# A graph network kernel on one core: SyncE's order in the self stage, and zero stores moved from pass zero to the last pass

## The chip, the core and the metric

The kernel runs on one core of a Trainium2 chip. Five engines work side by side, each through its own list of instructions, and meet through semaphores: TensorE (PE in the profile), VectorE (DVE), ScalarE (ACT), GpSimd (POOL) and SyncE (SP), which only issues DMAs here. ScalarE and GpSimd issue DMAs too. The metric is device time in microseconds (us) of one execution; less is better.

## What is computed

Two layers over a graph of 50,000 nodes with 64 features and 50,000 edges that are sorted by their target `dst`:

```
def step(h, _):                                   # first layer, ten times
    msgs = h[edge_src] * edge_weight[:, None]
    agg = segment_sum(msgs, edge_dst, N_NODES)
    return (1.0 - ALPHA) * agg + ALPHA * x, None
x = layernorm(x + h_after_ten_steps)

h_nodes  = mlp(x, self_layers)                    # second layer
messages = mlp(concat(x[s], e), msg_layers)       # s, r: every edge both ways
aggr     = segment_sum(messages, r, N_NODES)
x = layernorm(x + mlp(h_nodes + eps * h_nodes + aggr, node_layers))
```

An `mlp` is two times: product, bias, relu, layer norm with gain and bias.

## The kernel before

Edges lie on 128 partitions with 392 columns each. The work runs in stages, one after the other.

**Ten passes of the first layer.** Pass zero gathers rows of the input for 14 groups of 28 columns (`gather_first`, L682), scales and sums them along the edges (`scan_chunk`, L1167), and stores the running sums and the gathered rows. Beside it VectorE and TensorE work out tables of row numbers. Passes one to nine (in all ten passes; the last one, s = 9, is the tenth and is called the last pass here) gather the sums of the pass before (L689) and do the same. GpSimd issues one gather of 128 rows per column, 392 in a pass. A pass ends in `end_of_pass` (L699): GpSimd waits until all sums are stored, adds a carry of each partition to the table with an indirect DMA, and waits for it before the next pass gathers. In passes two to eight ScalarE loads and stores tiles for a second sum (`load_step`, `store_step`, L843 to L852); in the last pass it masks the sums (L875) and SyncE stores what it masked.

In pass zero ScalarE also copies the input (L820), issues 28 stores of zeros to the two add tables `aggr_src` (L832, 896 KB each, two per group), and loads tables for the row numbers (L815).

**Message stage.** 98 rounds of edges through the message network. GpSimd adds the messages to the two tables of zeros (L757); its first two adds wait for `zeroed`, the count of the zero stores.

**Self stage.** 49 rounds r of eight nodes per partition, in two sets of buffers b = r mod 2. The rounds are written out for the first nine and then looped two at a time, and every engine runs them in its own order:

- SyncE (`self_round`, L557 to L574) loads the row numbers `e_idx` (L560) and the nodes' x into `e_agg` (L563), stores the normalised rows `e_x` of round r-1 (L567), stores the gathered message sums of round r (`node_sums`, L570), and stores the self network's result of round r-6 (L574). Each of these has a wait ahead of it.
- GpSimd (`self_gathers`, L777) issues eight gathers per round into `e_got`. It waits for `e_idx`, for VectorE to have read the same buffer two rounds ago, and for the store of the message sums out of it.
- VectorE (`self_round`) adds `e_agg` and the gathered rows (`node_rows_x`, L1497), normalises them (L1308 to L1324), and does the elementwise half of the self network for rounds r-4 and r-5 in between (L1331 to L1391; the last of them the bias, right behind L1497).
- TensorE transposes the rows of round r-2 (L1731) and multiplies them (L1743, L1750, L1757); ScalarE does squares, roots and relus between.

**Node stage.** 49 rounds of the last network with the final layer norm, which read what the stages before stored.

The order on each engine is the order of the code. All tiles of the self stage lie in one large buffer, `xw`, so a row of the profile shows them by that name: `xw<-totals,e_idx` is the gather into `e_got`, `xw<-xp` the load of `e_agg`, `x<-xw` the store of `e_x`, `late<-sums` a mask of the last pass.

Of the kernel before, what the change touches and what calls it, by code (L numbers as in the profile page):

```python
# [7 lines left out]
D = 64  # L8
DE = 32
H = 128  # L10
P = 128
T = 392
# [4 lines left out]
U = 28  # L17
# [15 lines left out]
Q = 4  # L33
ROUNDS = T // Q
NROUNDS = ROUNDS // 2
# [3 lines left out]
NS = 2  # L39
# [15 lines left out]
def build_program(nc, A, out):  # L55
# [3 lines left out]
    OFF = bass.IndirectOffsetOnAxis  # L59
# [43 lines left out]
    with ctx:  # L103
# [220 lines left out]
        def live(x, total):  # L324

            return not isinstance(x, int) or 0 <= x < total

        def later(x, by):

            return not isinstance(x, int) or x >= by  # L330
# [47 lines left out]
        def nodes(r):  # L378

            return ds(NS * Q * r, NS * Q)  # L380
# [8 lines left out]
        def _(sp):  # L389
# [166 lines left out]
            def self_round(r, b):  # L556
                if live(r, NROUNDS):  # L557
                    if later(r, 2):
                        sp.wait_ge(e_gathered[b], 8 * NS * Q * (r - b))
                    sp.dma_start(e_idx[b][:, :], line(first_of)[:, nodes(r)]).then_inc(e_idx_loaded[b], 16)  # L560
                    if later(r, 2):
                        sp.wait_ge(ln_step, LN * (ROUNDS + r - 2) + 1)
                    sp.dma_start(e_agg[b], xp_g[:, nodes(r), :]).then_inc(self_loaded[b], 16)  # L563
                y = r - 1
                if live(y, NROUNDS):
                    sp.wait_ge(ln_step, LN * (ROUNDS + y + 1))
                    sp.dma_start(x1_g[:, nodes(y), :], e_x[1 - b]).then_inc(x1_stored[1 - b], 16)  # L567
                if live(r, NROUNDS):
                    sp.wait_ge(e_gathered[b], 8 * NS * Q * (r - b + 2))
                    sp.dma_start(nsum_g[:, nodes(r), :], e_got[b][:, :, D:2 * D]).then_inc(sums_kept[b], 16)  # L570
                y = r - 6
                if live(y, NROUNDS):
                    sp.wait_ge(out_ready, SELF[0] + NS * (y + 1))
                    sp.dma_start(self_g[:, nodes(y), :], e_y[b]).then_inc(self_stored[b], 16)  # L574

            rounds(sp, NROUNDS, LEAD_N, S_TAIL, self_round)
            for b in range(2):
# [71 lines left out]
        def _(pool):  # L649
# [54 lines left out]
            def one_pass(table, s):  # L704
                for b in range(2):
                    gather_group(table, s, 0, b)
                with pool.Fori(1, PAIRS) as i:
                    for b in range(2):
                        pool.wait_ge(scanned, T * s + U * (2 * i + b - 1))
                        gather_group(table, s, i, b)  # L710
# [8 lines left out]
            for b in range(2):  # L719
                pool.wait_ge(src_stored[b], 16 * PAIRS)  # L720
            pool.wait_ge(copied, 16 * (5 + 5 + 4))
            end_of_pass(0, run_sums[0][:, :])
            pool.wait_ge(node_rows_written, 32)
            pool.indirect_dma_start(tail_row[:, :], None, node_rows[:, :],
                                    OFF(ap=dst_t[:, T - 1:T], axis=0)).then_inc(tail_got, 16)

            def one_step(s, source, target):
                one_pass(run_sums[source][:, :], s)
                end_of_pass(s, run_sums[target][:, :])

            per_step(pool, one_step)
# [58 lines left out]
        def _(act):  # L790
# [26 lines left out]
            for g in range(GROUPS):  # L817
                for k in range(2 * g, 2 * g + 2):
                    if k < X_PARTS:
                        act.dma_start(xp[k * step:(k + 1) * step, :], A["x"][k * step:(k + 1) * step, :]).then_inc(x_copied, 16)  # L820
                if g == 1:
                    act.wait_ge(prep_ps, 2)
                    nc.scalar.activation(src_hi_t[:, 0:3, :], ps[1][:, 0:3 * P].rearrange("p (k n) -> p k n", n=P), ACT.Copy).then_inc(hi_t_ready, 1)
                    nc.scalar.activation(src_hi_t[0:T - 3 * P, 3, :], ps[1][0:T - 3 * P, 3 * P:4 * P], ACT.Copy).then_inc(hi_t_ready, 1)
                if g >= HIST_GROUPS:
                    act.wait_ge(hi_rows_written, 64)
                    upto = min(LOOK_0 * (g + 1 - HIST_GROUPS) * U // LOOK_SLOT, LOOK_0) // LOOK + 2
                    for c in range(look, upto):
                        load_look(c)
                    look = upto  # L830
                for h in range(2):
                    act.dma_start(agg_g[h][:, g * U:(g + 1) * U, :], zeros[:, :].unsqueeze(1).to_broadcast([P, U, D])).then_inc(zeroed, 16)  # L832
                act.wait_ge(scaled, CHUNKS * (g + 1))
            for c in range(look, LOOKS):
                load_look(c)
# [31 lines left out]
            s = K_STEPS - 1  # L867
            for g in range(GROUPS):
                b = g % 2
                for c in range(CHUNKS):  # L870
                    act.wait_ge(scanned, T * s + U * g + CH * (c + 1))
                    if g >= 2:
                        act.wait_ge(sums_stored[b][c], 16 * (PAIRS * s + g // 2))
                    for t in range(c * CH, (c + 1) * CH):
                        ins = nc.scalar.activation(ends[b][:, t, :], sums[b][:, t, :], ACT.Copy, scale=end9[:, g * U + t:g * U + t + 1])  # L875
                    ins.then_inc(masked, 1)
# [956 lines left out]
```

## Time and profile before

| | |
|---|---|
| median of three runs | 7916.84 us (7915.66 to 7918.96) |
| profiled execution | 7929.32 us, its span 7927.5 us |
| busy in the span: GpSimd | 5317.2 us (67%) |
| VectorE | 4871.5 us (61%) |
| TensorE | 3193.7 us (40%) |
| ScalarE | 1225.5 us (15%) |
| first to last gather of pass zero | 12.2 to 540.1 us |
| of passes one to nine | 569.4 to 5125.2 us |
| of the self stage | 6519.2 to 7301.3 us |

Shares of the span are means over stages with different limits, so they are read by stage. A row of the groups gives the line and the engine, what is written and read, the count, then busy time and mean of one, and behind the next bar the idle time of the engine just ahead of these instructions with what ended it. In a timeline the brackets behind a row hold that idle time. An engine marked with a q (SPq, ACTq) is a DMA being issued. "issue" means that the profile shows nothing that the engine waited for.

### The profile page before, as it was taken

To read this page: it belongs to the slowest core of one execution; us is meant where nothing else is said; L and a number is where in the kernel's file an instruction comes from. 1 tells how busy PE (TensorE), PEld (TensorE's weight loads), DVE (VectorE), ACT (ScalarE), POOL (GpSimd) and SP (SyncE) were. 2 spreads that over 40 slices of the span, in tenths; PEclk is the share of its full clock that TensorE was granted. 3 is DMA by queue.
4 is the path that set the end of the run, shared out by engine and by line. 5 is a ranking of instruction groups with operands and counts; after the bars stand their busy time and mean duration, and the time that the engine had idled before them with its cause. 6 is when DMAs were issued, how large, how long until landed. Compare 5 with 4: busy or idle time off the path is not lost. (4 is left out here: it accounts for less than half of the span.)

```text
span 7927.5 us, 110742 instructions
## 1 busy us (share of the span) xinstructions
PE 3193.7 (40%) x12596; PEld 2280.0 (29%) x12596; DVE 4871.5 (61%) x14883; ACT 1225.5 (15%) x3141; POOL 5317.2 (67%) x5181
## 2 busy tenths in 40 slices
PE   6643201111111111111111121188777765666787
PEld 1110001111111111111111111166666654555676
DVE  8866545445455454554545456588888864555788
ACT  0000000000000000000000012144444432333444
POOL 7767777777777777777777777768888874444000
PEclk7655555555555555555555555566666665555555
DMA  5653233333333333433333422244444433333554
GB/s 164 189 138 66 57 69 82 83 79 84 76 80 86 75 85 76 85 83 78 79 78 83 84 57 53 59 80 78 77 77 77 79 55 91 99 97 90 136 141 116
DMA packets 1240095, 697.94 MB, mean 88 GB/s; under 512 B 836746, under 2 KB 1101930, under 8 KB 1239268
## 3 DMA queue, kind: packets, MB, share of 16 engines
q0 software_dynamic: 215680, 193.40, 17.1%
q1 hardware_dynamic: 576559, 340.12, 14.7%
q10 hardware_dynamic: 447478, 161.13, 8.7%
q14 instruction: 354, 2.90, 0.1%
q8 instruction: 24, 0.39, 0.0%
HBM read 409.09 MB, written 304.10 MB: 90 GB/s over the span
## 5 line engine op out<-in xcount | busy, mean ns | idle before, releaser
L689 POOL DMA_INDIRECT got<-run_sums,idx x3528 | 3385.5, 960 | 1094.5 <-issue 1078.8
L1251 DVE TENSOR_TENSOR got<-got,weight 128x256 f32<-128x256 f32 x882 | 376.1, 426 | 1491.6 <-DMA got<-run_sums,idx 1490.4
L1167 DVE SCALAR_TENSOR_TENSOR sums<-sums,same,got 128x64 f32<-128x64 f32 x3528 | 1007.6, 286 | 396.7 <-DVE got L1253 38.9
L1680 PE MATMUL ps<-first_row_t 128*128 128x64 f32 x784 | 269.9, 448 | 1663.8 <-DVE first_row_t L1146 1661.7
L875 ACT ACTIVATE late<-sums,end 128x64 f32<-128x64 f32 x392 | 104.2, 336 | 4941.5 <-DVE sums L1167 4941.5
L1680 PE MATMUL ps<-late,first_row_t 128*128 128x64 f32 x784 | 270.0, 448 | 1314.8 <-DVE first_row_t L1146 1309.4
L757 POOL DMA_INDIRECT aggr_src<-xw,m_add x392 | 643.4, 1641 | 140.1 <-issue 91.0
L1680 PEld LDWEIGHTS ps<-first_row_t 128*128 128x128 f32 x784 | 196.2, 311 | 1737.4 <-DVE first_row_t L1146 1735.1
L1757 PEld LDWEIGHTS ps<-mean_h,xw 128*128 128x128 f32 x3136 | 608.3, 297 | 146.9 <-issue 146.9
L777 POOL DMA_INDIRECT xw<-totals,e_idx x392 | 374.7, 956 | 410.8 <-DMA e_idx<-first_of 256.7
L1757 PE MATMUL ps<-mean_h,xw 128*128 128x1 f32 x3136 | 616.6, 327 | 0.0
L1680 PEld LDWEIGHTS ps<-late,first_row_t 128*128 128x128 f32 x784 | 196.3, 311 | 1388.5 <-DVE first_row_t L1146 1382.7
L747 POOL DMA_INDIRECT xw<-run_sums,m_src x392 | 448.1, 1143 | 143.5 <-issue 118.0
L682 POOL DMA_INDIRECT got<-in_x,first_row_t x392 | 399.8, 1020 | 136.4 <-issue 117.7
L1253 DVE TENSOR_TENSOR got<-got,xw 128x256 f32<-128x256 f32 x882 | 375.5, 426 | 118.4 <-DVE got L1251 6.7
L785 POOL DMA_DIRECT2D xw<-aggr_src x49 | 42.0, 856 | 525.7 <-DMA xw<-aggr_src 514.9
L1743 PE MATMUL ps<-xw,w_msg 96*128 96x512 f32 x392 | 283.6, 863 | 202.0 <-DVE xw L1349 198.4
L1644 PE MATMUL ps<-row_table,late 128*128 128x392 f16 x392 | 187.9, 479 | 390.1 <-DVE late L1116 383.7
L1154 DVE SCALAR_TENSOR_TENSOR step_sum<-step_sum,step_keep,ps 128x64 f32<-128x64 f32 x784 | 219.4, 280 | 147.8 <-PE ps L1680 84.3
L1750 PE MATMUL ps<-wc_msg,xw 128*128 128x65 f32 x1568 | 231.0, 310 | 64.9 <-ACT xw L905 64.9
L1691 PE MATMUL ps<-ident,src_slot 128*128 128x128 f32 x392 | 103.8, 429 | 376.6 <-DVE src_slot L1226 362.7
L1750 PEld LDWEIGHTS ps<-wc_msg,xw 128*128 128x128 f32 x1568 | 227.7, 230 | 76.6 <-ACT xw L905 76.6
(248 smaller groups left out, 7314.5 us busy)
## 6 DMA issues: line engine op xcount, KB each, us to landing
run_sums<-sums SPq DMA_DIRECT2D x882, 128.0 KB, 2.3
got<-run_sums,idx POOLq DMA_INDIRECT x3528
aggr_src<-zeros ACTq DMA_DIRECT2D x28, 896.0 KB
step_dst<-dst_vals ACTq DMA_DIRECT2D x392, 64.0 KB
late<-dst_vals ACTq DMA_DIRECT2D x392, 64.0 KB
dst_x<-step_sum ACTq DMA_DIRECT2D x784, 32.0 KB
totals<-xw SPq DMA_DIRECT2D x196, 128.0 KB, 2.0
src_x<-got SPq DMA_DIRECT2D x14, 896.0 KB, 6.0
```

Source lines behind the costliest of these rows:

```text
L682: pool.indirect_dma_start(got[g % 2][:, t, :], None, A["x"][:, :], OFF(ap=first_row_t[:, g * U + t:g * U + t + 1], axis=0)).then_inc(gathe ...
L689: pool.indirect_dma_start(got[b][:, t, :], None, table, OFF(ap=idx[b][:, t:t + 1], axis=0)).then_inc(gathered[b][t // CH], 16)
L747: pool.indirect_dma_start(x_in[b][:, t, :], None, run_sums[LAST][:, :], OFF(ap=m_src[b][:, t:t + 1], axis=0)).then_inc(m_got[b], 16)
L757: pool.indirect_dma_start(aggr_src[t % 2][:, :], OFF(ap=m_add[o][:, t:t + 1], axis=0), dsum[o][:, t, :], None, compute_op=ALU.add).then_in ...
L777: pool.indirect_dma_start(e_got[b][:, t, :], None, totals[:, :], OFF(ap=e_idx[b][:, t:t + 1], axis=0)).then_inc(e_gathered[b], 16)
L1167: V.scalar_tensor_tensor(sums[b][:, t, :], prev, same[:, ds(g * U + t, 1)], rows_s[:, t - c * CH, :], ALU.mult, ALU.add).then_inc(scanned, 1)
L1251: V.tensor_tensor(rows_c, rows_c, bc(step_weight[:, at], D), ALU.mult).then_inc(scaled, 1)
L1253: V.tensor_tensor(rows_c, rows_c, xw[:, at, :], ALU.add).then_inc(scaled, 1)
L1680: M(ps_step[h % 2], step_hot[h % 2], step_x[h], start=True, stop=True).then_inc(step_mm, 1)
L1743: M(bank(s, b)[:, :], weights, rows_t, start=True, stop=True).then_inc(h_done, 1)
L1750: M(output(s, b)[:, t, 0:D + 1], ht[b][s][:, t * P:(t + 1) * P], wc[m][:, :], start=True, stop=True)
L1757: ins = M(output(s, b)[:, t, D + 1:D + 2], sq[b][s][:, t * P:(t + 1) * P], mean_h[:, :], start=True, stop=True)
```

## The change

Three edits:

- SyncE's self round: the store of `e_x` is that of round r-2 and stands ahead of the load of `e_agg`, whose own wait goes (the store's wait implies it). The store of message sums is that of round r-1 and stands at the round's end, behind the store of self rows.
- GpSimd's gather of the tail row numbers moves from ahead of pass one to between pass one's last gather and its end.
- ScalarE's 28 zero stores move from pass zero to the last pass, two ahead of each group's masks.

```diff
             def self_round(r, b):
...
                     sp.dma_start(e_idx[b][:, :], line(first_of)[:, nodes(r)]).then_inc(e_idx_loaded[b], 16)
-                    if later(r, 2):
-                        sp.wait_ge(ln_step, LN * (ROUNDS + r - 2) + 1)
-                    sp.dma_start(e_agg[b], xp_g[:, nodes(r), :]).then_inc(self_loaded[b], 16)
-                y = r - 1
+                y = r - 2
                 if live(y, NROUNDS):
                     sp.wait_ge(ln_step, LN * (ROUNDS + y + 1))
-                    sp.dma_start(x1_g[:, nodes(y), :], e_x[1 - b]).then_inc(x1_stored[1 - b], 16)
+                    sp.dma_start(x1_g[:, nodes(y), :], e_x[b]).then_inc(x1_stored[b], 16)
                 if live(r, NROUNDS):
-                    sp.wait_ge(e_gathered[b], 8 * NS * Q * (r - b + 2))
-                    sp.dma_start(nsum_g[:, nodes(r), :], e_got[b][:, :, D:2 * D]).then_inc(sums_kept[b], 16)
+                    sp.dma_start(e_agg[b], xp_g[:, nodes(r), :]).then_inc(self_loaded[b], 16)
                 y = r - 6
                 if live(y, NROUNDS):
                     sp.wait_ge(out_ready, SELF[0] + NS * (y + 1))
                     sp.dma_start(self_g[:, nodes(y), :], e_y[b]).then_inc(self_stored[b], 16)
+                y = r - 1
+                if live(y, NROUNDS):
+                    sp.wait_ge(e_gathered[1 - b], 8 * NS * Q * (y - (1 - b) + 2))
+                    sp.dma_start(nsum_g[:, nodes(y), :], e_got[1 - b][:, :, D:2 * D]).then_inc(sums_kept[1 - b], 16)
...
             end_of_pass(0, run_sums[0][:, :])
-            pool.wait_ge(node_rows_written, 32)
-            pool.indirect_dma_start(tail_row[:, :], None, node_rows[:, :],
-                                    OFF(ap=dst_t[:, T - 1:T], axis=0)).then_inc(tail_got, 16)
...
                 one_pass(run_sums[source][:, :], s)
+                if isinstance(s, int) and s == 1:
+                    pool.wait_ge(node_rows_written, 32)
+                    pool.indirect_dma_start(tail_row[:, :], None, node_rows[:, :],
+                                            OFF(ap=dst_t[:, T - 1:T], axis=0)).then_inc(tail_got, 16)
                 end_of_pass(s, run_sums[target][:, :])
...
-                for h in range(2):
-                    act.dma_start(agg_g[h][:, g * U:(g + 1) * U, :], zeros[:, :].unsqueeze(1).to_broadcast([P, U, D])).then_inc(zeroed, 16)
                 act.wait_ge(scaled, CHUNKS * (g + 1))
...
             s = K_STEPS - 1
             for g in range(GROUPS):
                 b = g % 2
+                for h in range(2):
+                    act.dma_start(agg_g[h][:, g * U:(g + 1) * U, :], zeros[:, :].unsqueeze(1).to_broadcast([P, U, D])).then_inc(zeroed, 16)
```

On SyncE, one round of the self stage before, an odd one, with the semaphore that each DMA waits for in brackets (`e_gathered1` counts the gathers into the odd buffers, `ln_step` VectorE's steps of the layer norm, `out_ready` its finished self rows):

```order
L560 DMA e_idx<-first_of 128x8 [waits e_gathered1]
L563 DMA xw<-xp 128x512 [waits ln_step]
L567 DMA x<-xw 128x512 [waits ln_step]
L570 DMA node_sums<-xw 128x8x64 [waits e_gathered1]
L574 DMA self_out<-xw 128x512 [waits out_ready]
```

The same round after the change:

```order
L560 DMA e_idx<-first_of 128x8 [waits e_gathered1]
L564 DMA x<-xw 128x512 [waits ln_step]
L566 DMA xw<-xp 128x512
L570 DMA self_out<-xw 128x512 [waits out_ready]
L574 DMA node_sums<-xw 128x8x64 [waits e_gathered0]
```

The store of sums has moved to the end and waits for the other buffer, that of the round before; the load of x has gone behind the store of x and has no wait of its own.

On ScalarE, the end of pass eight's edge steps and the beginning of the last pass's masks, before:

```order
L848 TENSOR_LOAD late
L848 ISA x2
L852 ISA
L852 DMA dst_x<-step_sum 128x64
L875 ACTIVATE late<-sums,end 128x64 x392
```

and after the change:

```order
L847 TENSOR_LOAD late
L847 ISA x2
L851 ISA
L851 DMA dst_x<-step_sum 128x64
L870 DMA aggr_src<-zeros 128x28x64 x2
L876 ACTIVATE late<-sums,end 128x64 x28
```

The first pair of zero stores stands directly behind the last store of an edge step, and the 392 masks are cut into groups of 28 with a pair of stores ahead of each.

## Rows read from the trace of the kernel before

**Rows 1.** Groups of instructions, whole span, two lines of the self stage.

```profile
L777 POOL DMA_INDIRECT xw<-totals,e_idx x392 | 374.7, 956 | 410.8 <-DMA e_idx<-first_of 256.7 <-issue 116.2 <-DVE xw L1316 29.9
...
L1497 DVE SCALAR_TENSOR_TENSOR xw<-xw 128x512 f32<-128x512 f32 x49 | 33.9, 692 | 264.1 <-DMA xw<-totals,e_idx 246.8 <-issue 17.3
```

**Rows 2.** Timeline of GpSimd: start, duration, instruction, idle before; first and last gather.

```profile
6903.70 0.95 POOL L777 DMA_INDIRECT xw<-totals,e_idx  x1 [6.10 <-DMA e_idx<-first_of]
...
6912.46 0.94 POOL L777 DMA_INDIRECT xw<-totals,e_idx  x1 [0.30 <-issue]
```

**Rows 3.** Timeline of SyncE, the same round.

```profile
6899.27 0.41 SPq L570 DMA_DIRECT2D node_sums<-xw  x1
...
6900.51 0.35 SPq L560 DMA_DIRECT2D e_idx<-first_of  x1
```

**Rows 4.** Timeline of VectorE: the first use of two rounds' gathered rows.

```profile
6899.47 0.69 DVE L1497 SCALAR_TENSOR_TENSOR xw<-xw 128x512 f32<-128x512 f32 x1 [3.98 <-DMA xw<-totals,e_idx]
...
6915.75 0.69 DVE L1497 SCALAR_TENSOR_TENSOR xw<-xw 128x512 f32<-128x512 f32 x1 [4.46 <-DMA xw<-totals,e_idx]
```

**Rows 5.** Timeline of VectorE, L1497 alone: rounds 0, 1, 4 and 48.

```profile
6530.99 0.69 DVE L1497 SCALAR_TENSOR_TENSOR xw<-xw 128x512 f32<-128x512 f32 x1 [36.16 <-DMA xw<-totals,e_idx]
6546.34 0.69 DVE L1497 SCALAR_TENSOR_TENSOR xw<-xw 128x512 f32<-128x512 f32 x1 [10.53 <-DMA xw<-totals,e_idx]
...
6592.09 0.69 DVE L1497 SCALAR_TENSOR_TENSOR xw<-xw 128x512 f32<-128x512 f32 x1 [6.76 <-DMA xw<-totals,e_idx]
...
7304.21 0.69 DVE L1497 SCALAR_TENSOR_TENSOR xw<-xw 128x512 f32<-128x512 f32 x1 [4.04 <-DMA xw<-totals,e_idx]
```

**Rows 6.** Gathers: all of pass zero, its stretch 300 to 535 us, the last pass.

```profile
L682 POOL DMA_INDIRECT got<-in_x,first_row_t x392 | 399.8, 1020 | 136.4 <-issue 117.7
...
L682 POOL DMA_INDIRECT got<-in_x,first_row_t x184 | 180.0, 978 | 56.1 <-issue 56.1
...
L689 POOL DMA_INDIRECT got<-run_sums,idx x379 | 364.9, 963 | 115.5 <-issue 112.2 <-DVE sums L1167 3.4
```

**Rows 7.** Timeline of TensorE, matmuls of one round, merged.

```profile
6903.94 3.68 PE L1750 MATMUL ps<-wc_self,xw 128*128 128x65 f32 x16 [3.06 <-ACT xw L905]
6909.82 2.46 PE L1743 MATMUL ps<-xw,w_self 64*128 64x512 f32 x4 [2.21 <-DVE xw L1349]
6912.21 3.57 PE L1757 MATMUL ps<-mean_h,xw 128*128 128x1 f32 x16
6915.65 1.09 PE L1731 MATMUL ps<-ident,xw 128*128 128x128 f32 x4
```

**Rows 8.** Groups of VectorE between 6650 and 7290 us, 40 rounds.

```profile
L1497 DVE SCALAR_TENSOR_TENSOR xw<-xw 128x512 f32<-128x512 f32 x40 | 27.7, 692 | 174.4 <-DMA xw<-totals,e_idx 169.8 <-issue 4.6
```

**Rows 9.** Timeline of all engines, from pass zero to pass one.

```profile
542.34 8.53 ACTq L832 DMA_DIRECT2D aggr_src<-zeros  x2
...
542.99 8.40 SPq L433 DMA_DIRECT2D run_sums<-sums  x7
...
557.15 1.62 POOL L699 DMA_INDIRECT run_sums<-carry,fix_row  x1 [16.05 <-issue]
...
568.13 1.00 POOL L724 DMA_INDIRECT tail_row<-node_rows,dst_t  x1 [9.36 <-DMA run_sums<-carry,fix_row]
569.44 0.95 POOL L689 DMA_INDIRECT got<-run_sums,idx  x1 [0.31 <-issue]
```

**Rows 10.** Timeline of GpSimd, from pass one to pass two.

```profile
1072.78 1.62 POOL L699 DMA_INDIRECT run_sums<-carry,fix_row  x1 [6.94 <-issue]
1077.06 0.99 POOL L689 DMA_INDIRECT got<-run_sums,idx  x1 [2.65 <-issue]
```

**Rows 11.** Timeline of all engines, from pass eight to the last pass.

```profile
4608.69 11.20 ACTq L852 DMA_DIRECT2D dst_x<-step_sum  x5
...
4625.64 1.62 POOL L699 DMA_INDIRECT run_sums<-carry,fix_row  x1 [7.41 <-issue]
...
4629.74 0.98 POOL L689 DMA_INDIRECT got<-run_sums,idx  x1 [2.48 <-DMA run_sums<-carry,fix_row]
```

**Rows 12.** Timeline of ScalarE, the first pair of zero stores.

```profile
45.91 33.08 ACTq L832 DMA_DIRECT2D aggr_src<-zeros  x2
```

## The prediction

> **What bounds the kernel now.** I read the groups of instructions first, to see which engine waits for what and how much of it. Two groups stand out in the self stage (49 rounds): GpSimd's gathers of sums (L777) sit idle 410.8 us, 256.7 of it until a DMA of row numbers lands, and VectorE's first use of the gathered rows (L1497) sits idle 264.1 us, 246.8 of it until the gathers land [rows 1]. The two waits take turns, so I read one round on four engines. GpSimd issues eight gathers, 6903.70 to 6912.46, one per 1.25 us, and had waited 6.10 us before the first [rows 2]. SyncE issues the store of the previous sums at 6899.27, the moment those gathers have landed, and the next row numbers only behind it, at 6900.51; GpSimd starts 3.19 us later [rows 3]. VectorE takes the rows at 6915.75, having waited 4.46 us, 16.28 us after it took the round before [rows 4]. That is a closed ring of one round: gathers land, sums stored and numbers loaded, gathers issued (8 x 1.25 = 10.0 us), landing. No engine is full in it. First to last round it takes (7304.21 - 6530.99) / 48 = 16.11 us a round [rows 5].
>
> The ten passes are another matter: there GpSimd gathers without a break (963 to 978 ns and a gap of 0.30 us each [rows 2, 6]), so only what lies between two passes or stretches a gather counts.
>
> **The change part by part.**
>
> *Self stage.* SyncE's instructions stay 49 of each kind; four waits per round turn into four others. Round r now loads its row numbers after a wait for the gathers of round r-2, which are long done, and stores the sums of r-1 at its end. So the numbers of a round land while GpSimd gathers the round before. I go through what is now queued behind each wait. The load of x (e_agg) stands behind the store of normalised row r-2, which VectorE finishes one whole round ahead of needing e_agg: covered by that round. The row numbers of r+1 stand behind the store of self rows (waits for the bias of VectorE's round r-1) and the store of sums r-1. VectorE's bias comes right behind L1497, so it is done 2 x 0.69 = 1.4 us after L1497 began; then SyncE needs about the 1.24 us it now needs from sums to numbers, GpSimd the 3.19 us, and from the first gather to L1497 it is 6915.75 - 6903.70 = 12.05 us. Sum 17.9 us [rows 2, 3, 4]. But this ring spans two rounds (two buffers), so it asks for only 8.9 us a round. GpSimd alone asks for 10.0 plus one gap of 0.30, so 10.3 us.
>
> What is late next is VectorE: its round without the L1497 wait is 16.28 - 4.46 = 11.82 us. That still contains its waits for ScalarE, which hang on VectorE's own row sums and so move with it. TensorE's four groups of a round are 3.68 + 2.46 + 3.57 + 1.09 = 10.8 us [rows 7], under 11.82. So VectorE bounds at 11.8, GpSimd and TensorE close behind.
>
> The gain: 264.1 us of L1497 waits, less 36.16 for the stage's first round, which stays, is 227.9 [rows 1, 5]. In the first four intervals the pipe is still filling, VectorE has little to do, and GpSimd's 10.3 us is the floor: they take 6592.09 - 6530.99 = 61.1 now and 4 x 10.3 = 41.2 then, a gain of 19.9, where their four waits (10.53 us the first, 6.76 the last) add up to 36.8. So 227.9 - 36.8 + 19.9 = **-211 us**. Bounds: the middle of the stage has 174.4 us of wait in 40 rounds, 4.36 each [rows 8], so 44 rounds give 191.8 where my remainder gives 191.1; a quarter of a us more or less per round is 12 us either way.
>
> *Zero stores, out of pass zero.* While GpSimd and VectorE are busy in pass zero the 28 stores cost nothing but a stretch of gathers: 978 ns against 963 ns in the last pass, which has none [rows 6]. Their harm is at the boundary into pass one. The last pair is issued at 542.34, seven stores of sums then need 8.40 us to issue, the carry goes out at 557.15 after 16.05 us of idle, and the next gather starts 12.29 us after it, a row gather between [rows 9]. At an ordinary boundary the idle is 6.94 us and the next gather starts 4.28 us after the carry [rows 10]. The difference is 9.1 + 8.0 = 17.1 us. It includes the moved row gather (568.13 to 569.44, 1.31 us), which now lies in the 6.94 us that GpSimd waits after pass one's gathers, so it is free there (1.31 us if that cover were gone). A store of source rows and two table loads share the queues at this boundary and stay, so I take -15 us, between -8 and -17.
>
> *Zero stores, into the last pass.* Three costs. First, ScalarE is done with the edge steps at 4608.69 + 11.20 = 4619.9, so the first pair goes out there, 5.7 us ahead of the carry of pass eight at 4625.64 [rows 11]. That is the collision of pass zero again, at another boundary. Nothing at all would be the lower bound; the upper one is the 25.8 us from a pair's issue to the next gather chain in pass zero (568.13 - 542.34), counted from 4619.9: 4645.7 against 4629.74, 16 us. Only 256 KB of sums are in flight here instead of the source rows, tables and seven stores, so I take the middle, +8. Second, the stretch of gathers: the last pass is GpSimd's too, so (978 - 963) x 392 = +6, and pass zero gives back about 160 x 15 ns = -2.4 where GpSimd is its bound. Net +3.5, from 0 to (1020 - 963) x 392 = 22 by the mean of all of pass zero [rows 6]. Third, ScalarE's issue of a pair ahead of its masks: 8.53 us [rows 9] against a group of 28 x 1.26 = 35 us, and the masks have the rest of the group to catch up; nothing. Only if a pair took the 33.08 us of the first one [rows 12] would the masks be late. The last pair is out a group ahead of the pass's end, so that boundary is clear.
>
> A rule of the Trainium skill speaks against this part ("DMA: Bandwidth & Descriptors", "Issuing engines are not separate DMA queues"): transfers from any engine's queue run on the same 16 DMA engines and interleave, so a transfer that is moved is not a transfer saved. By it alone the move gains nothing, which would put the sum 15 us higher at one boundary. The stretch from 963 to 978 ns agrees with it.
>
> *Sum.* -211 - 15 + 8 + 3.5 = -214.5 us. The profiled execution takes 7929.32 us and would take 7715; it lies 12.5 us above the median of the runs, 7916.84, from which the same sum gives **7702 us**.
>
> **The rivals.**
>
> *TensorE holds the round.* If its wait for VectorE's scaling (2.21 us, [rows 7]) stays beside its 10.8 us, a round is 13.0, and 44 x (13.0 - 11.82) = +52: 7754 us. For it: TensorE would be busy over nine tenths of the round. Against: its other wait, 3.06 us for ScalarE, hangs on the late rows and goes with them. Chance 0.15.
>
> *Zeros hold the gathers.* If in the last pass each pair keeps the gathers from landing for the 8.53 us that its issue takes, 14 pairs cost 119 us: 7702 + 119 = 7821 us. The rule above (the Trainium skill, same page and section) is what it would rest on. Against: in pass zero the same pairs stood beside gathers that slowed by 15 ns. Chance 0.04.
>
> *Nothing changes.* GpSimd waits for something else that also follows on the previous gathers, the round stays 16.1, and -3.5 is left of the whole: 7913 us. For it: three other conditions stand ahead of a gather. Against: each belongs to round r-2. Chance 0.03.
>
> *Slower.* The ring of 17.9 us closes over one round instead of two: the next numbers sit behind the bias, the store of self rows and the store of sums, so that SyncE stays a round behind. Then a round costs 17.9 - 16.1 = 1.8 us more, 48 x 1.8 = +86 - 3.5: 7999 us. It decides at a ring that takes over 16.1 us per round. Against: SyncE waits nowhere for the gathers of the round that GpSimd works on. Chance 0.03.
>
> **How the numbers follow.** The forecast has 0.75. A measurement of this kernel tells about 0.2% (16 us) from no change. Faster: 0.75 + 0.15 + 0.04 = 0.94. Same: 0.03. Slower: 0.03. The low end: 12 from the round, 2 at the first boundary, 8 at the second, 3.5 of stretch, so 7676. The high end by the same terms is 12 + 7 + 8 + 18 = 45 above, 7747; the TensorE case adds a little to reach 7754, so I take 7760, which leaves out 0.10 above and a thin tail below.
>
> **What would show it.** Right: L1497 starts about 11.8 us apart with hardly any wait, L777 waits for VectorE or the issue and no longer for e_idx; the first gather of pass one follows the carry of pass zero by about 4 us; the boundary into the last pass is some 8 us longer than in the profile of before; the mean of a gather in the last pass is about 978 ns. Wrong: L1497 still waits several us per round (SyncE or the store of sums has taken the place of the numbers), rounds of 13 us with TensorE never idle, or gathers in the last pass of over a us.

## The result, and the profile after

The changed kernel takes 7703.08 us (median; 7700.24 to 7708.8), the kernel before beside it 7917.9 (7915.66 to 7921.6): a ratio of 0.9729, 95% interval 0.9712 to 0.9746. The forecast was 7702, its range 7676 to 7760. From L724 on most lines of the new file have a number one higher (ScalarE's between the two places of the zero stores one lower): L1498 is what was L1497, L778 what was L777.

The profiled execution takes 7700.24 us, its span 7698.4 against 7927.5. The two lines of the self stage in the groups of the whole span, to be held against [rows 1]:

```profile
L778 POOL DMA_INDIRECT xw<-totals,e_idx x392 | 433.1, 1105 | 133.6 <-issue 116.3 <-DVE xw L1321 10.5 <-DMA e_idx<-first_of 4.0
...
L1498 DVE SCALAR_TENSOR_TENSOR xw<-xw 128x512 f32<-128x512 f32 x49 | 33.8, 689 | 52.6 <-DMA xw<-totals,e_idx 52.5
```

The wait for row numbers has shrunk from 256.7 to 4.0 us, and VectorE's wait at the gathered rows from 264.1 to 52.6. But a gather's mean has risen from 956 to 1105 ns. VectorE's timeline at that line, rounds 0, 1, 2 and 48 (before: [rows 5]):

```profile
6518.88 0.69 DVE L1498 SCALAR_TENSOR_TENSOR xw<-xw 128x512 f32<-128x512 f32 x1 [35.43 <-DMA xw<-totals,e_idx]
6529.14 0.69 DVE L1498 SCALAR_TENSOR_TENSOR xw<-xw 128x512 f32<-128x512 f32 x1 [5.45 <-DMA xw<-totals,e_idx]
6539.44 0.69 DVE L1498 SCALAR_TENSOR_TENSOR xw<-xw 128x512 f32<-128x512 f32 x1 [5.49 <-DMA xw<-totals,e_idx]
...
7075.99 0.69 DVE L1498 SCALAR_TENSOR_TENSOR xw<-xw 128x512 f32<-128x512 f32 x1
```

First to last round: 557.1 us, 11.61 a round, against 773.2 and 16.11. That is 216.1 us less. The two boundaries are next, one timeline of the changed kernel (before: [rows 9, 11]):

```profile
542.06 0.95 POOL L682 DMA_INDIRECT got<-in_x,first_row_t  x1 [0.30 <-issue]
...
553.65 1.62 POOL L699 DMA_INDIRECT run_sums<-carry,fix_row  x1 [10.64 <-issue]
555.29 0.38 SPq L477 DMA_DIRECT2D step_edges<-step_i  x1
...
557.74 1.00 POOL L689 DMA_INDIRECT got<-run_sums,idx  x1 [2.47 <-DMA run_sums<-carry,fix_row]
...
4602.86 4.00 ACTq L870 DMA_DIRECT2D aggr_src<-zeros  x2
...
4610.18 1.62 POOL L699 DMA_INDIRECT run_sums<-carry,fix_row  x1 [9.00 <-issue]
4614.70 0.98 POOL L689 DMA_INDIRECT got<-run_sums,idx  x1 [2.90 <-DMA run_sums<-carry,fix_row]
```

From the last gather of pass zero to the first of pass one it is 15.7 us, where it was 569.44 - 540.15 = 29.3. At the other end 9.00 us of idle and 4.52 from carry to gather stand for 7.41 and 4.10, 2.0 us more. So 216.1 + 13.6 - 2.0 = 227.7 of the 229.1 us between the two spans have a place. The medians differ by 214.8 only: the profiled run before lay 11.4 us above this median of 7917.9, the one after 2.8 below its own, and the experiments show that most of the 13.6 us is no lasting gain.

One round of the changed kernel, from the timeline of all engines (weight loads left out):

```profile
6805.13 0.69 DVE L1355 TENSOR_TENSOR xw<-xw,c_self 128x512 f32<-128x512 f32 x1
6805.20 1.43 POOL L778 DMA_INDIRECT xw<-totals,e_idx  x1 [0.30 <-issue]
6805.73 0.69 DVE L1498 SCALAR_TENSOR_TENSOR xw<-xw 128x512 f32<-128x512 f32 x1
...
6806.33 0.69 DVE L1392 TENSOR_TENSOR xw<-xw,beta_self 128x512 f32<-128x512 f32 x1
...
6806.93 0.94 POOL L778 DMA_INDIRECT xw<-totals,e_idx  x1 [0.30 <-issue]
6806.93 0.68 DVE L1309 TENSOR_REDUCE xw<-xw 128x8 f32<-128x512 f32 x1
...
6808.12 0.68 DVE L1313 SCALAR_TENSOR_TENSOR xw<-xw 128x512 f32<-128x512 f32 x1
6808.18 2.05 POOL L778 DMA_INDIRECT xw<-totals,e_idx  x1 [0.30 <-issue]
6808.56 0.36 SPq L560 DMA_DIRECT2D e_idx<-first_of  x1
6808.72 0.69 DVE L1365 SCALAR_TENSOR_TENSOR xw<-xw 128x512 f32<-128x512 f32 x1
6808.93 0.63 ACT L882 ACTIVATE xw<-xw 128x512 f32<-128x512 f32 x1 [2.39 <-DVE xw L1313]
6809.47 1.25 ACT L906 ACTIVATE xw<-ps,cols_self 128x512 f32<-128x512 f32 x2
6809.59 0.69 DVE L1317 TENSOR_REDUCE xw<-xw 128x8 f32<-128x512 f32 x1 [0.18 <-ACT xw L882]
...
6810.60 1.14 ACT L911 ACTIVATE xw<-xw 128x512 f32<-128x512 f32 x2
...
6811.64 0.29 ACT L888 ACTIVATE xw<-xw,eps_out 128x8 f32<-128x8 f32 x1
...
6811.97 0.20 DVE L1321 RECIPROCAL xw<-xw 128x8 f32<-128x8 f32 x1 [1.69 <-ACT xw L888]
6812.35 0.23 ACT L917 ACTIVATE xw<-ps 128x4 f32<-128x4 f32 x2
...
6812.55 0.26 DVE L1332 SCALAR_TENSOR_TENSOR xw<-xw,ps 128x4 f32<-128x4 f32 x2 [0.38 <-ACT xw L917]
6812.76 0.69 DVE L1325 TENSOR_TENSOR xw<-xw 128x512 f32<-128x512 f32 x1
6813.03 1.25 POOL L778 DMA_INDIRECT xw<-totals,e_idx  x1 [0.30 <-issue]
...
6816.02 2.47 PE L1744 MATMUL ps<-xw,w_self 64*128 64x512 f32 x4 [1.51 <-DVE xw L1350]
...
6817.41 0.69 DVE L1498 SCALAR_TENSOR_TENSOR xw<-xw 128x512 f32<-128x512 f32 x1
```

Three things are to be seen. L1498 comes without a wait, so the gathers are in time. VectorE now waits inside its round, 1.69 us for ScalarE's root L888: its sums L1317 are done at 6810.28, but ScalarE takes the relus and squares of the hidden layer (L906, L911) first. And some gathers are long, 1.25 to 2.05 us, where a quiet one is 0.94.

### The profile page after: what moved, and what is told of

Same layout as the page of the kernel before. It is cut to its first block and busy times, and to the rows that moved or that the text cites. A ratio compares the mean times of both kernels' runs of the same rounds, so it can differ in the third digit from the quotient of the medians.

```text
span 7698.4 us, 110702 instructions
## 1 busy us (share of the span) xinstructions
PE 3200.8 (42%) x12596; PEld 2294.9 (30%) x12596; DVE 4867.1 (63%) x14883; ACT 1226.9 (16%) x3141; POOL 5372.3 (70%) x5181
## 5 line engine op out<-in xcount | busy, mean ns | idle before, releaser
L778 POOL DMA_INDIRECT xw<-totals,e_idx x392 | 433.1, 1105 | 133.6 <-issue 116.3
L1645 PE MATMUL ps<-row_table,late 128*128 128x392 f16 x392 | 191.1, 488 | 373.9 <-DVE late L1117 367.4
```

Source lines behind the costliest of these rows:

```text
L778: pool.indirect_dma_start(e_got[b][:, t, :], None, totals[:, :], OFF(ap=e_idx[b][:, t:t + 1], axis=0)).then_inc(e_gathered[b], 16)
```

## The experiments

**The three edits apart.** The kernel before with SyncE's self round alone, the first piece of the diff shown with the change:

> The kernel before with the edit of SyncE's self round alone. By the prediction's ring: about 7918 - 211 = 7707 us; by the profile of after, where the stage took 216 us less, 7702 us. If part of the gain came from the moved zero stores (a rival: emptier DMA queues in the self stage), it would be well above 7710.

Measured: 7700.7 us, ratio 0.9725 (0.9712 to 0.9738). L1497 runs from 6523.4 to 7081.1, 11.62 us a round. This edit is the whole gain.

With the zero stores alone, its last two pieces:

> The kernel before with the zero stores moved to the last pass alone. By the prediction: the boundary into pass one 15 us shorter, of which the row gather's 1.3 us is not part here, the boundary into the last pass 8 us longer, 3.5 us of stretch: 7918 - 13.7 + 8 + 3.5, so 7916 us. By the profile of after, where the boundary into the last pass took 2 us more and gathers there did not stretch: about 7918 - 12 + 2 = 7908 us. By the rival that the same bytes cost the same anywhere: 7918 us.

Measured: 7915.29 us beside 7916.75, ratio 0.9999 (0.999 to 1.0008). No net gain. Its timeline at the first boundary tells why:

```profile
552.36 1.62 POOL L699 DMA_INDIRECT run_sums<-carry,fix_row  x1 [10.79 <-issue]
553.50 0.38 SPq L477 DMA_DIRECT2D step_edges<-step_i  x1
553.94 0.55 SPq L477 DMA_DIRECT2D step_nodes<-step_j  x1
554.54 0.58 SPq L478 DMA_DIRECT2D step_at<-step_ij  x1
565.64 1.00 POOL L724 DMA_INDIRECT tail_row<-node_rows,dst_t  x1 [11.66 <-DMA run_sums<-carry,fix_row]
```

The idle before the carry has fallen from 16.05 to 10.79 us, but the carry lands as late as ever, 11.66 us against 9.36 [rows 9], with no zeros near it. The rule of the Trainium skill that the prediction weighed ("DMA: Bandwidth & Descriptors", "Issuing engines are not separate DMA queues") says that transfers started by any engine run on the same 16 DMA engines and interleave; the prediction drew from it that a transfer moved is not a transfer saved. The net of 0.9999 agrees with that.

With the tail gather alone, the two pieces between:

> The kernel before with the one row gather moved behind pass one's gathers alone. The prediction prices it at 1.3 us where it stood and at nothing where it goes: 7917 us, which a measurement can't tell from 7918; in the trace the first gather of pass one should follow the carry by about 11 us instead of 12.3. If the gather held something else up, 7919 us or more.

Measured: 7915.08 us, ratio 0.9999 (0.999 to 1.0008). It changes nothing that can be measured.

**The last pair alone.** All zeros stay in pass zero of the kernel before, and the last pair goes out one group earlier:

```diff
-                for h in range(2):
-                    act.dma_start(agg_g[h][:, g * U:(g + 1) * U, :], zeros...
+                for z in range(GROUPS)[g:g + 1 + (g == GROUPS - 2)] if g < GROUPS - 1 else ():
+                    for h in range(2):
+                        act.dma_start(agg_g[h][:, z * U:(z + 1) * U, :], zeros...
```

> The kernel before, with only the last pair of zero stores issued one group earlier; all 28 stay in pass zero. If the harm of the zeros is the collision of the last pair with the end of pass zero, as the prediction has it, the carry of pass zero goes out about 5 us earlier and lands in 3 us instead of 10: 7918 - 12 = 7906 us, the whole gain of the move. If it is the sum of all 28 stores in pass zero, nothing changes: 7918 us.

Measured: 7905.43 us, ratio 0.9988 (0.9979 to 0.9997): about 11 us less by the medians, where moving all of them gave 1.5, though the two intervals overlap. The idle before the carry is 10.81 us here too; the landing still takes 10.25. So the expected 7906 us came out without the half of its reason that was the landing. What the zeros cost at this boundary is the last pair's 5 us of idle: in the trace the boundary is 4.4 us shorter (24.9 us between the gathers on its two sides, against 29.3), and what makes the rest of the 11 us is not shown.

**SyncE's two edits apart.** The normalised rows stored a round later and the load of x behind them, while the sums are still stored in their own round (behind the self rows):

```diff
-                y = r - 1
+                y = r - 2
...
-                if live(r, NROUNDS):
-                    sp.wait_ge(e_gathered[b], ...)
-                    sp.dma_start(nsum_g[:, nodes(r), :], e_got[b]...
...
+                if live(r, NROUNDS):
+                    sp.wait_ge(e_gathered[b], ...)
+                    sp.dma_start(nsum_g[:, nodes(r), :], e_got[b]...
```

> The kernel before; in SyncE's self round the store of normalised rows is that of round r-2 and stands ahead of the load of x as in the change, but the store of sums stays that of round r, at the round's end. By the prediction the store of sums is what held the numbers: the ring of 16.1 us stays, 7918 us. If the store of normalised rows had held SyncE up, a round of about 12 us and 7720 us.

Measured: 7906.08 us, ratio 0.9986 (0.9977 to 0.9996). L1496 from 6518.5 to 7278.6, 15.84 us a round. The ring of gathers, sums and numbers stays: in its timeline the sums are stored at 6911.67, the next numbers loaded behind them at 6912.24, and GpSimd starts 3.13 us later.

The store of sums alone a round later and at the end, the normalised rows as before:

```diff
-                if live(r, NROUNDS):
-                    sp.wait_ge(e_gathered[b], ...)
-                    sp.dma_start(nsum_g[:, nodes(r), :], e_got[b]...
...
+                y = r - 1
+                if live(y, NROUNDS):
+                    sp.wait_ge(e_gathered[1 - b], ...)
+                    sp.dma_start(nsum_g[:, nodes(y), :], e_got[1 - b]...
```

> The kernel before; only the store of sums is moved, to that of round r-1 at the round's end; the store of normalised rows stays that of round r-1. The numbers of r+1 then stand behind the scaling of rows r-1, 7.7 us after L1497 of r-1: 7.7 + 1.5 for SyncE + 3.2 + 12.05 = 24.5 us over two rounds, 12.2 us a round, just above VectorE's 11.8: 7918 - 48 x 3.9 = 7731 us. If the store of normalised rows did not matter at all, the whole gain: 7702 us.

Measured: 7811.87 us, ratio 0.9867 (0.985 to 0.9883); 13.90 us a round. The expectation missed by 81 us. A timeline of this kernel shows what holds it:

```profile
6800.33 0.69 DVE L1498 SCALAR_TENSOR_TENSOR xw<-xw 128x512 f32<-128x512 f32 x1 [1.42 <-DMA xw<-totals,e_idx]
...
6808.09 0.36 SPq L567 DMA_DIRECT2D x<-xw  x1
...
6808.74 0.36 SPq L571 DMA_DIRECT2D self_out<-xw  x1
6809.19 0.39 SPq L575 DMA_DIRECT2D node_sums<-xw  x1
...
6810.13 0.36 SPq L560 DMA_DIRECT2D e_idx<-first_of  x1
...
6814.71 0.94 POOL L778 DMA_INDIRECT xw<-totals,e_idx  x1 [3.00 <-DMA e_idx<-first_of]
...
6828.79 0.72 DVE L1498 SCALAR_TENSOR_TENSOR xw<-xw 128x512 f32<-128x512 f32 x1 [1.92 <-DMA xw<-totals,e_idx]
```

The store of rows (L567) waits until VectorE has normalised the newest round, 7.8 us after L1498; the first gather starts 4.6 us after the issue of the numbers behind it, where it took 3.19 before [rows 2, 3], and from there it is 14.1 us to L1498, not 12.05. Over two rounds that is 28.5 us, 14.2 a round. This is the forecast's ring over two rounds with another wait in it; the changed kernel escapes it because its store of rows asks only for round r-2. Each edit alone leaves a ring through the gathers; with both, L1498 no longer waits for them.

**What bounds the round now.** The sums of the changed kernel stored twice, to see whether transfers beside the gathers stretch them:

```diff
                     sp.dma_start(nsum_g[:, nodes(y), :], e_got[1 - b]...
+                    sp.dma_start(grid(node_sums_again)[:, nodes(y), :], e_got[1 - b]...
...
```

GpSimd then waits for both stores before it fills the buffer again.

> The changed kernel; each store of sums is made twice, the second to a table that nothing reads. The profile of after has gathers of 1.1 us instead of 0.95 us, the longest ones beside SyncE's stores, so that GpSimd's round is 8 x 1.405 = 11.2 us of 11.6. If a store beside the gathers stretches them by about 1 us per round, GpSimd comes to 12.3 us and takes the bound: + 48 x 0.7 = +34, about 7737 us. If the stretch has another cause, the round stays: 7703 us.

Measured: 7709.23 us, ratio 0.9738 (0.9722 to 0.9755). The mean of a gather is 1066 ns, as in the run with SyncE's edit alone (1066) and below the 1105 of the changed kernel's profile. The bytes of that store don't stretch the gathers.

ScalarE's root L888 put ahead of the squares of the hidden layer:

```diff
                 hidden(SELF, m, b)
-                squares(SELF, m, b)
                 if live(r, NROUNDS):
                     row_dev(ROUNDS + r + 1)
+                squares(SELF, m, b)
                 u_squares(SELF, m - 2, b)
```

> The changed kernel; ScalarE takes the root of the row variances ahead of the squares of the hidden layer in its self round, so that VectorE waits about 0.7 us instead of 1.69 us for it. If VectorE bounds the stage, as the prediction has it, a round is 10.6 us: 7703 - 47 = 7656 us. If GpSimd bounds it (11.2 us), a round is 11.2: 7703 - 18 = 7685 us. If TensorE does (10.8 us and a wait of 1.55 for VectorE that stays), no gain: 7703 us.

Measured: 7701.17 us, ratio 0.9727 (0.971 to 0.9743), no gain. In VectorE's timeline the wait has only moved down ScalarE's queue, from L1321 to L1332:

```profile
6812.71 0.20 DVE L1321 RECIPROCAL xw<-xw 128x8 f32<-128x8 f32 x1 [0.66 <-ACT xw L888]
6814.33 0.26 DVE L1332 SCALAR_TENSOR_TENSOR xw<-xw,ps 128x4 f32<-128x4 f32 x2 [1.42 <-ACT xw L917]
```

So the whole order was changed: behind the row squares come the squares of u, the mean squares and the root, then the relus; the hidden squares go behind the next round's roots:

```diff
-                mlp_first(SELF, m, b)
+                transposed_rows(SELF, m)
+                u_dev(SELF, m - 3)
+                hidden_dev(SELF, m - 2)
+                squares(SELF, m - 1, 1 - b)
+                relu(SELF, m - 2, b)
                 if live(r, NROUNDS):
                     row_squares(ROUNDS + r + 1, e_x[b])
-                hidden(SELF, m, b)
-                squares(SELF, m, b)
+                u_squares(SELF, m - 2, b)
+                mean_squares(SELF, m - 1, 1 - b)
                 if live(r, NROUNDS):
                     row_dev(ROUNDS + r + 1)
-                u_squares(SELF, m - 2, b)
+                hidden(SELF, m, b)
```

> The changed kernel with ScalarE's self round in another order, nothing added or left out. Now a round is the mean squares (L917), the copy of the transposed rows, the roots, relu, the row squares (L882), the relus of the hidden layer and their squares, the root for the rows (L888), the squares of u (L934); in the new order the row squares are followed by the squares of u, the mean squares and the root for the rows at once, then the relus of the hidden layer, and their squares come behind the roots of the next round. In the trace of the changed kernel VectorE waits 1.69 us per round for L888 and 0.38 for L917, both behind 2.4 us of relus and squares of the hidden layer that VectorE doesn't need, while TensorE needs 10.6 us of a round of 11.61 and GpSimd 10.3 to 11.2. Theory that the ring VectorE - ScalarE sets the round (in-order ScalarE, not the load of an engine): the two waits shrink together to about 0.8 us, the round falls to what TensorE or GpSimd asks, 10.7 to 11.2 us, 7703 - 48 x (0.4 to 0.9) = 7660 to 7684 us, and L1498 waits for the gathers here and there. Rival, GpSimd's gathers set the round at 11.6: 7703, with the wait at L1498. Rival, VectorE's own work sets it: 7703, with the wait moved to another of its lines, as when only L888 was moved ahead.

Measured: 7686.38 us, ratio 0.9698 (0.9683 to 0.9713); that interval just touches the one of the changed kernel. In the trace the round is (7069.9 - 6524.3) / 48 = 11.37 us, and VectorE waits for other things. The gathers and VectorE's use of them in the groups of the whole span of this kernel:

```profile
L778 POOL DMA_INDIRECT xw<-totals,e_idx x392 | 429.2, 1095 | 128.7 <-issue 121.7 <-DMA totals<-carry,fix_half 2.5 <-DVE xw L1329 2.1
...
L1502 DVE SCALAR_TENSOR_TENSOR xw<-xw 128x512 f32<-128x512 f32 x49 | 33.9, 692 | 115.6 <-DMA xw<-totals,e_idx 109.6 <-issue 5.9
```

And VectorE's waits of one of its rounds, from the timeline:

```profile
6807.55 0.69 DVE L1502 SCALAR_TENSOR_TENSOR xw<-xw 128x512 f32<-128x512 f32 x1 [1.74 <-DMA xw<-totals,e_idx]
...
6812.62 0.20 DVE L1325 RECIPROCAL xw<-xw 128x8 f32<-128x8 f32 x1 [0.45 <-ACT xw L888]
6812.74 0.25 DVE L1336 SCALAR_TENSOR_TENSOR xw<-xw,ps 128x4 f32<-128x4 f32 x2
```

Of 1.69 + 0.38 us of waiting for ScalarE 0.45 is left, and the gathers are late again, by 1.74 us. GpSimd's gathers and the idle time ahead of them, nearly all of it the gaps of issue, come to (429.2 + 128.7) / 49 = 11.39 us a round, which is the whole round. Five profiles without this order have rounds of 11.61 to 11.70 us, the two with it (the other is that of the last run below) 11.37 and 11.41. So ScalarE's order set the round at 11.61, and GpSimd sets it at 11.37.

**What stretches the gathers.** In the kernel with that order GpSimd copies the row numbers itself, and SyncE loads none:

```diff
-                    sp.dma_start(e_idx[b][:, :], line(first_of)[:, nodes(r)])...
...
+                nc.gpsimd.tensor_copy(e_idx[b][:, :], first_of_t[:, nodes(r)]).then_inc(e_idx_loaded[b], 16)
```

> The kernel with ScalarE's new order, and in it no load of row numbers by SyncE: they lie in on-chip memory since pass zero (first_of_t), so GpSimd copies the eight columns of a round into e_idx itself, ahead of its gathers. Nothing is left out. With ScalarE's new order alone the round is 11.37 us, VectorE waits at its first use for the gathers (115.6 us in the stage against 52.6), and a gather takes 1110 ns on average where a quiet one takes 944: one or two gathers of a round take 1.4 to 2.0 us, and they begin within half a us of the load of row numbers. Theory that this load stretches them: the mean falls to 0.95 to 1.0 us, GpSimd's round to 8 x 1.25 to 1.3 plus the copy, 10.5 to 10.9, where TensorE's 10.6 is next: 48 x 0.45 to 0.8 = 22 to 38 us less, 7686 - 30 = 7656 (7648 to 7664). Rival, the stores of sums or of self rows stretch them: the mean stays 1.1 us, and the copy with its waits adds 0.2 to 0.5 us to each round of the engine that is the bound, 7696 to 7710. Rival, VectorE's own load sets the round: 7686.

Measured: 7720.44 us, ratio 0.974 (0.9724 to 0.9756), 34 us more than with the order alone. The gathers and the copy in the groups of the whole span:

```profile
L777 POOL DMA_INDIRECT xw<-totals,e_idx x392 | 416.5, 1063 | 156.0 <-issue 110.0 <-POOL e_idx L770 45.8 <-DMA node_sums<-xw 0.3
...
L770 POOL COPY e_idx<-first_of_t 128x8 int32 (+1 forms) x49 | 15.6, 319 | 1.9 <-DMA totals<-carry,fix_half 1.8
```

The mean is still 1063 ns, so the load isn't the cause. The copy with the wait for it costs GpSimd (15.6 + 45.8) / 49 = 1.25 us a round and the round grows to 12.03: GpSimd is the bound there.

What stretches them is in the rows of the round of the changed kernel shown above, as far as times can show it. A gather that begins while VectorE runs an operation with two inputs in on-chip memory takes longer by what is left of that operation, less 0.12 us. The gather at 6805.20: L1355 ends at 6805.82, 0.94 + 0.62 - 0.12 = 1.44, measured 1.43. At 6813.03: L1325 ends at 6813.45, 0.94 + 0.42 - 0.12 = 1.24, measured 1.25. At 6808.18 two such follow each other, L1313 and L1365, to 6809.41: 0.94 + 1.23 - 0.12 = 2.05, measured 2.05. The one at 6806.93 begins with 0.09 us of L1392 left, stands beside a reduction of one input after that, and takes 0.94. Between 6700 and 6900 us the trace has 139 gathers; 44 take over 1.0 us, and all 44 begin inside such an operation. For 30 the sum comes out with the end of that operation, for 14 with the end of the one right behind it, each within 0.02 us; what decides between the two is open. Of the 95 others 19 begin inside one, each with less than 0.1 us of it left. The trace of before shows why its gathers were short: between 6650 and 7290 us only 10 of 315 are long, and 33 begin 0.01 to 0.04 us after the start of such an operation (32 of them of L1381) and take 0.94 us, so a gather that starts together with the operation is not held. The Trainium skill has the rule ("SBUF — State Buffer", "Who interferes with whom"): a VectorE instruction with two inputs in SBUF contends with a GpSimd instruction that reads SBUF, and the one that was issued first goes through. These rows agree with it, if what the gather reads there is its row numbers. No run took VectorE's second input away, so the cause rests on this match in time, in place of two transfers that were tried and are not it.

**The late landing.** SyncE's three stores of the step tables behind the carry (L477, L478) put off to pass one's second group, their loads to the third:

```diff
-                    sp.wait_ge(weights_step, 4)
-                    for table, t in ((step_edges, step_i), (step_nodes, step_j)):
...
                     for g in range(GROUPS):
+                        if g == 1:
+                            sp.wait_ge(weights_step, 4)
+                            for table, t in ((step_edges, step_i), (step_nodes, step_j)):
...
+                        if g == 2:
+                            sp.wait_ge(steps_kept, 16 * 4)
```

> The changed kernel, but SyncE's three stores of the step tables (4 bytes per element, scattered) go out behind the second group of pass one instead of right behind the carry of pass zero, and the two loads of them a group later. Theory that those stores share the DMA engines with the carry and delay its landing: the first gather of pass one starts about 3 to 4 us after the carry in place of 10 to 14, the boundary is 7.5 us shorter, about 7696 us. Rival, the carry lands late for another reason (the stores of sums and the index loads at its side): 7703 us and the wait stays 8 to 11 us. Second rival, the step tables are needed sooner than that: VectorE would wait for them in pass one and the time would rise by a few us.

Measured: 7701.2 us, ratio 0.9717 (0.9704 to 0.9731). The carry lands after a wait of 2.53 us:

```profile
554.75 1.00 POOL L691 DMA_INDIRECT got<-run_sums,idx  x1 [2.53 <-DMA run_sums<-carry,fix_row]
```

But the time isn't told apart from the changed kernel's: the ratio is lower by 0.0012, some 9 us, and the two intervals overlap.

**The best of it.** ScalarE's new order, all zeros in pass zero with the last pair early, and the later step tables:

> What the runs point to, together: the changed kernel with ScalarE's new order in the self stage, the zero stores back in pass zero but with the last pair a group earlier, and the stores of the step tables behind pass one's second group. Nothing is left out. The first took 7686 us by itself; against the changed kernel, whose zeros in the last pass were worth nothing net, the early last pair should keep the 5.4 us of issue at the boundary into pass one, clear the 2 us at the boundary into the last pass, and the later step tables keep the carry from landing late: by the run with the early last pair alone 11 us in all. Forecast 7686 - 11 = 7675 (7668 to 7684). Rival, the early pairs delay the gathers of the last groups of pass zero by as much as they save at the boundary: 7686. Rival, what the early last pair gained before is already in the changed kernel, whose tail gather and zeros lie elsewhere: 7686 too, but with pass one's first gather no earlier than 557.7 us.

Measured: 7683.09 us, ratio 0.9699 (0.9685 to 0.9712). The carry's wait is 2.62 us, the round 11.41. It beats the kernel before; against the changed kernel it is 20 us lower by the medians, with intervals that just touch. It does not measurably beat the one with ScalarE's order alone: of the 11 us forecast on top of that one, 3 are there by the medians, although pass one's first gather starts at 553.39 us in its trace and at 564.89 in the other.

## Why the prediction came out, step by step

- *What bounds the kernel now.* The ring of gathers, sums and numbers was there: breaking it alone gives the whole gain, and either half of the edit leaves a ring (15.84 and 13.90 us). One count was off: five waits of SyncE's a round become four, not four others.
- *Self stage, -211.* Measured -216.1. The four intervals in which the pipe fills were put at 41.2 us and take 41.3 (10.26, 10.30, 11.27 and 9.46). The 44 rounds behind them were to gain 191.1 us and gain 196.3; they take 11.72 us each, where the forecast's 11.82 was a single round's. That VectorE's waits for ScalarE "move with it" held; that VectorE therefore bounds did not say enough: of the 2.07 us that it waited at L1321 and L1332, 1.6 came from ScalarE's order, and changing that order gave 17 us by the medians.
- *GpSimd's 10.3 us.* Mis-sized. 8 x 1.25 already holds all eight gaps, so by its own rows it was 10.0. And it took gathers of 0.95 us from a trace in which only 10 of 315 were held by VectorE. With the ring gone more of them begin inside VectorE's operations, and they take 1105 ns, 8 x 1.41 = 11.2 us a round. That it cost nothing is luck: 11.61 happened to stand above it.
- *TensorE's 10.8.* The four groups of a round sum to 10.6, its wait for VectorE is 1.5 us.
- *First boundary, -15.* This step failed, though the profile shows -13.6. 5.4 us are the zeros' (idle 16.05 to 10.64). The 8.0 us from the carry to the next gather (1.3 of them the row gather) were blamed on them too, but with no zeros at this boundary the carry still waited 11.66 and 10.25 us. In eleven of twelve profiles with the step tables stored right behind it the wait is 8.2 to 12.4 us, in the changed kernel's own it happens to be 2.47; in both with the tables later it is 2.5 to 2.6. So the tables are the likely cause. One difference stands out: in the eleven the first table is issued 1.13 to 1.21 us after the carry, while the carry's own issue of 1.62 us still runs, and in the changed kernel's profile 1.64 us after it (553.65 and 555.29), just behind that issue. Whether this decides it one profile can't show. A saving of some 8 us is also less than the medians can show, whose intervals reach 11 to 13 us either way.
- *Boundary into the last pass, +8.* Mis-sized: +2.0. The issue of the pair took 4.00 us, not 8.53, and the carry was held 1.6 us.
- *Stretch of gathers, +3.5.* Not there: 965 ns in the last pass with the zeros, 963 without; pass zero between 300 and 535 us 992 without them, 978 with (the other profiles: 974 to 991 without, 968 to 977 with). The 15 ns between the two passes were never the zeros'.
- *Tail gather, free.* Nothing measured.
- *The sum.* -214.5 forecast, -214.8 measured, by terms that differ: self stage -216, the zeros and the tail about zero. The 5 us too little in the one and the 3.5 too much in the other hide each other, so the agreement to 0.3 us is luck. And if the move gains nothing, its three terms go together: that sum is -211, not 15 us higher as the prediction has it.
- *The rivals.* TensorE at 13.0 us: no, its wait shrank to 1.5. Zeros that hold the gathers: no, 965 ns. Nothing changes, and a slower ring: no; but the run with the sums alone shows that SyncE's order can close a longer ring when one store asks for the newest round.

The lines show the gathers after, pass zero between 300 and 535 us and the last pass between 4640 and 5120; the rows of before are in [rows 6]:

```profile
L682 POOL DMA_INDIRECT got<-in_x,first_row_t x182 | 180.6, 992 | 55.5 <-issue 55.2 <-DVE sums L1168 0.3
...
L689 POOL DMA_INDIRECT got<-run_sums,idx x372 | 359.2, 965 | 113.4 <-issue 109.4 <-DVE sums L1168 3.4 <-DMA run_sums<-late 0.6
```

## What to carry to other kernels

When one DMA queue serves several buffers, ask of each wait which round it names: a single store that asks for the newest round closes a ring around everything behind it. A duration taken from a stage in which the engines wait for each other holds for that timing, so price an engine again for the company that it will have. When a wait on an in-order engine is to go, move all of what stands ahead of it, since moving one instruction only moves the wait.

## What was not expected

- Gathers that begin inside a VectorE operation with two inputs in on-chip memory end as late as if they waited for it: a mean of 956 ns before, 1105 after, up to 2.05 us.
- GpSimd waited 2.5 to 2.6 us for the carry of 128 rows to land, but 8.2 to 12.4 in the eleven profiles with three small scattered stores 1.13 to 1.21 us behind it.
- From the issue of the row numbers, 128x8, to the first gather it was 3.19 us before, and 4.6 us behind three stores of 256 KB in the run with the sums alone.
